# One attention layer of a four-layer gated block: the softmax is divided after the product with the values, not before

## The chip, the cores and the metric

The kernel runs on one core of one Trainium2 chip. The metric is device time in microseconds (us) of one execution. Its engines are called PE (TensorE; PEld is its weight load), DVE (VectorE), ACT (ScalarE), POOL (GpSimd) and SP (the queue that issues the loads); PSUM is the memory that PE writes to, SBUF the on-chip memory that holds everything else.

## What is computed

`reference()` runs four layers over a residual stream x of 2 batches x 1024 tokens x 256 columns. Each layer adds a gated attention and a gated feed-forward block to x. The change touches the attention of layer 1 only (counted from 0). Its 4 heads have 64 columns each; the queries come from x, the keys and values from 77 context rows and from the 1024 tokens themselves:

```
qn = rmsnorm(q, qn_g) * SCALE
kn = rmsnorm(k, kn_g)
attn = jnp.einsum('bhid,bhjd->bhij', qn, kn)
attn = jnp.where(full_mask[:, None, None, :], attn, -jnp.finfo(attn.dtype).max)
attn = jax.nn.softmax(attn, axis=-1)
out = jnp.einsum('bhij,bhjd->bhid', attn, v)
```

## The kernel before

`timeline()` (line 135) writes the order of all work out: it puts each phase of each job into a slot, with a rank inside the slot, and every engine's program walks through the one sorted list and does its share of each phase. So a phase that stands earlier in the list is in front on every engine's queue, and an engine that waits holds up all that is behind it. `plan_...` functions walk through the same list first and hand out buffers and semaphore counts; a `Ring` gives its buffers out in turn, and `Hold.until` says which event frees one.

A batch of layer 1 has 8 tiles of 128 queries. A tile has two `pair1` jobs, one for heads 0 and 1 and one for heads 2 and 3, so there are 16 pairs in a batch and 32 in all; one pair starts in every slot. A pair has five phases:

- phase 0, slot n: PE multiplies queries and keys (line 1420, 8 matmuls of which each head has half) into the two wide PSUM buffers; DVE takes the maximum of the 77 context scores (line 2188), of the 1024 token scores (line 2190) and of both (line 2192), head by head.
- phase 1, slot n: ACT takes the exponentials of the 1024 token scores (line 1801) into an SBUF buffer `H_whole` and of the 77 context scores (line 1804) in `SC`, with their sums; DVE adds the two sums (line 2198), inverts (line 2200), and multiplies the context part (line 2202) and the token part (line 2203) with the inverse. The last one raises `normal`.
- phase 2, slot n+1: PE waits for `normal` of both heads and turns (transposes against an identity, line 1123) the two context parts into one PSUM bank and the first halves of the token parts into two more; ACT copies two of these banks out (lines 1809 and 1812), DVE the third (line 2209).
- phase 3, slot n+1: PE turns the second halves; ACT copies one bank (line 1815), DVE the other (line 2209).
- phase 4, slot n+2: PE multiplies the turned exponentials with the values (line 1455, 4 + 32 matmuls) into the PSUM bank `ops`, in which the output lies turned: rows are the columns of the heads, columns are queries.

After the second pair of a tile, `out1` splits `ops` into a high and a low part (ACT line 1637 in `out_high`, DVE line 1941 in `out_low`), PE projects it (lines 1108 to 1110) and DVE adds it to x (line 1947). Between these, `query1` prepares the queries of later tiles: PE projects (lines 1108 to 1110), ACT copies, DVE normalises (lines 1929, 1917, 1919, 1923), PE turns, DVE multiplies with the gain (line 2169), PE makes the context scores (line 1404) and DVE masks them (lines 2176 and 2179). The turned banks, the projections and the query's results all take their PSUM bank from one ring of three, `small_banks`, so that each has to wait until the bank three takes before has been read.

A slot whose phase 4 belongs to the second pair of a tile is called odd here: it also has `out1`, the projection and the turn of a query. The others, called even, have the context scores of a query. The order in a slot goes by rank: phase 4 (0.05), phase 2 (0.1), `out1` phase 0 (0.15), phase 0 (0.2), phase 3 (0.3), phase 1 (0.4), `out1` phase 1 (0.7), and then the queries, tokens, router and weights (1).

The lines of phase 1 on DVE, as they were:

```
e.wait_ge(*j.ctx_exp[r])
e.tensor_reduce(tn[:, o + 6:o + 7], tn[:, o + 4:o + 6], X_AXIS, ALU.add).then_inc(*steps.next())
e.wait_ge(*steps.at)
e.reciprocal(tn[:, o + 7:o + 8], tn[:, o + 6:o + 7]).then_inc(*steps.next())
e.wait_ge(*steps.at)
e.tensor_scalar(ctx_part, ctx_part, tn[:, o + 7:o + 8], None, ALU.mult)
e.tensor_scalar(pb[:, :], pb[:, :], tn[:, o + 7:o + 8], None, ALU.mult).then_inc(j.normal[r][0], 1)
```

Of the kernel before, what the change touches and what calls it, by code (L numbers as in the profile page):

```python
# [12 lines left out]
P = 128  # L13
# [308 lines left out]
def build_program(nc, A):  # L322
    ctx = ExitStack()
    with ctx:
# [65 lines left out]
        V2 = sb("V2", [KC, 8, 2, 32])  # L390
        V3 = sb("V3", [KC, 512], F32, values23_at)
        ones2 = sb("ones2", [KC, 2, 32])
        kT0 = sb("kT0", [P, 2, B, KC], F32, keys23_at)
        ctxT1 = sb("ctxT1", [P, 2, B * KC], F32, keys23_at + 1248)
        V0 = sb("V0", [KC, B, D], F32, values23_at)
# [435 lines left out]
        def plan_pair1(j, p):  # L831

            if p == 0:
                assert at["summing"] is None
                j.q, j.k1 = at["q1", j.tile], at["k1_at"]
                j.up = [up_ring.take() for _ in range(2)]
                j.wide_free = [j.up[0].free + j.up[1].free, acc_free[0] + acc_free[1]]
                j.tn, j.scored, j.top = tn_ring.take(), [], []
                for _ in range(2):
                    j.scored.append(raised("scored"))  # L840
                    j.top.append(raised("score_max"))
                if j.h == 1:
                    j.q.qT.until(j.scored[1])
            elif p == 1:
                j.pb, j.exp, j.ctx_exp, j.normal = [], [], [], []
                for _ in range(2):
                    j.pb.append(h_ring.take())
                    j.exp.append(raised("score_exp"))
                    j.ctx_exp.append(raised("score_exp"))
                    j.normal.append(raised("p_normal"))  # L850
                for u in j.up:
                    u.until(j.exp[0])
                for i in range(2):
                    acc_free[i] = [j.exp[1]]
                j.tn.until(j.normal[1])
            elif p == 2:
                j.ps4, j.p_turned, j.pT, j.pT_at = [], [], [pT_ring.take(), big_ring.take()], []
                j.pT_words = [j.pT[1].it[3][:, r * 1024:(r + 1) * 1024] for r in range(2)]
                for i in range(3):
                    j.ps4.append(small_banks.take())  # L860
                    j.p_turned.append(raised("p_turned"))
                    j.pT_at.append(raised("pT_moved") if i == 2 else raised("pT_copied"))
                    j.ps4[i].until(j.pT_at[i])
                if j.h == 1:
                    j.q.sc.until(j.p_turned[0])
            elif p == 3:
                for i in range(2):
                    j.ps4.append(small_banks.take())
                    j.p_turned.append(raised("p_turned"))
                    j.pT_at.append(raised("pT_moved") if i == 1 else raised("pT_copied"))  # L870
                    j.ps4[3 + i].until(j.pT_at[3 + i])
                    j.pb[i].until(j.p_turned[3 + i])
            else:
                if j.h == 0:
                    j.q.ops = ops_ring.take()
                j.pv = raised("values_done")
                for i in range(2):
                    j.pT[i].until(j.pv)
                j.q.pv = j.pv

        def plan_out1(j, p):
            if p == 0:
# [236 lines left out]
        def tensor(e):  # L1119
# [51 lines left out]
            for j, p in order:  # L1171
# [238 lines left out]
                elif kind == "pair1":  # L1410
                    c = j.h
                    if p == 0:
                        e.wait_ge(*j.q.qT_at)
                        e.wait_ge(*j.k1)
                        for r in range(2):
                            for t in j.wide_free[r]:
                                e.wait_ge(*t)
                        for n in range(2):
                            for r in range(2):
                                m = e.matmul(wide[r][:, n * BANK:(n + 1) * BANK], j.q.qT.it[64 * r:64 * r + 64, c * P:(c + 1) * P],  # L1420
                                             KT1[64 * r:64 * r + 64, c, n * 512:(n + 1) * 512], start=True, stop=True)
                                if n == 1:
                                    m.then_inc(j.scored[r][0], 1)
                    elif p == 2:
                        e.wait_ge(*j.normal[0])
                        e.wait_ge(*j.normal[1])
                        wait_free(j.ps4[0])
                        for r in range(2):
                            h = 2 * c + r
                            m = turn(j.ps4[0].it[0:KC, r * P:(r + 1) * P], j.q.sc.it[:, h * KC:(h + 1) * KC])  # L1430
                        m.then_inc(j.p_turned[0][0], 1)
                        for r in range(2):
                            wait_free(j.ps4[1 + r])
                            for a in range(4):
                                m = turn(j.ps4[1 + r].it[:, a * P:(a + 1) * P], j.pb[r].it[3][:, a * P:(a + 1) * P])
                            m.then_inc(j.p_turned[1 + r][0], 1)
                    elif p == 3:
                        for r in range(2):
                            wait_free(j.ps4[3 + r])
                            for a in range(4):  # L1440
                                m = turn(j.ps4[3 + r].it[:, a * P:(a + 1) * P], j.pb[r].it[3][:, 512 + a * P:512 + (a + 1) * P])
                            m.then_inc(j.p_turned[3 + r][0], 1)
                    elif p == 4:
                        if c == 0:
                            wait_free(j.q.ops)
                        for i in (0, 1, 2):
                            e.wait_ge(*j.pT_at[i])
                        for blk in (TPB,) + tuple(range(TPB)):
                            if blk == 4:
                                e.wait_ge(*j.pT_at[3])  # L1450
                                e.wait_ge(*j.pT_at[4])
                            kp = P if blk < TPB else KC
                            for r in range(2):
                                src = j.pT[0].it[0:KC, r * P:(r + 1) * P] if blk == TPB else j.pT_words[r][:, blk * P:(blk + 1) * P]
                                m = e.matmul(j.q.ops.it[64 * r:64 * r + 64, c * P:(c + 1) * P],
                                             V1[0:kp, blk, (2 * c + r) * 64:(2 * c + r + 1) * 64], src, start=blk == TPB and c == 0,
                                             stop=blk == TPB - 1, skip_group_check=True)
                        m.then_inc(j.pv[0], 1)
# [154 lines left out]
        def scalar(e):  # L1613
# [25 lines left out]
            for j, p in order:  # L1639
# [155 lines left out]
                elif kind == "pair1":  # L1795
# [10 lines left out]
                    elif p == 2:  # L1806
                        e.wait_ge(*j.p_turned[0])
                        wait_free(j.pT[0])
                        e.activation(j.pT[0].it[0:KC, 0:2 * P], j.ps4[0].it[0:KC, 0:2 * P], ACT.Copy).then_inc(j.pT_at[0][0], 1)
                        e.wait_ge(*j.p_turned[1])  # L1810
                        wait_free(j.pT[1])
                        e.activation(j.pT_words[0][:, 0:512], j.ps4[1].it[:, :], ACT.Copy).then_inc(j.pT_at[1][0], 1)
# [3 lines left out]

                elif kind == "out1":
                    if p == 0:
                        e.wait_ge(*j.q.pv)
                        out_high(j, 2)  # L1820

                elif kind == "router":
# [67 lines left out]
        def vector(e):  # L1890
# [70 lines left out]
            for j, p in order:  # L1961
# [219 lines left out]
                elif kind == "pair1":  # L2181
                    tn = j.tn.it
                    if p == 0:
                        wait_free(j.tn)
                        e.wait_ge(*j.q.sc_at)
                        for r in range(2):
# [4 lines left out]
                            e.wait_ge(*steps.at)  # L2191
                            e.tensor_reduce(tn[:, o + 3:o + 4], tn[:, o:o + 2], X_AXIS, ALU.max, negate=True).then_inc(j.top[r][0], 1)
                    elif p == 1:
                        for r in range(2):
                            h, o = 2 * j.h + r, 8 * r
                            pb, ctx_part = j.pb[r].it[3], j.q.sc.it[:, h * KC:(h + 1) * KC]
                            e.wait_ge(*j.ctx_exp[r])
                            e.tensor_reduce(tn[:, o + 6:o + 7], tn[:, o + 4:o + 6], X_AXIS, ALU.add).then_inc(*steps.next())
                            e.wait_ge(*steps.at)
                            e.reciprocal(tn[:, o + 7:o + 8], tn[:, o + 6:o + 7]).then_inc(*steps.next())  # L2200
                            e.wait_ge(*steps.at)
                            e.tensor_scalar(ctx_part, ctx_part, tn[:, o + 7:o + 8], None, ALU.mult)
                            e.tensor_scalar(pb[:, :], pb[:, :], tn[:, o + 7:o + 8], None, ALU.mult).then_inc(j.normal[r][0], 1)
                    elif p in (2, 3):
                        i = 2 if p == 2 else 4
                        e.wait_ge(*j.p_turned[i])
                        if p == 2:
                            wait_free(j.pT[1])
                        e.tensor_copy(j.pT_words[1][:, (p - 2) * 512:(p - 1) * 512], j.ps4[i].it[:, :]).then_inc(j.pT_at[i][0], 1)  # L2209

                elif kind == "out1":
                    if p == 0:
# [530 lines left out]
```

## Time and profile before

| what | value |
| --- | --- |
| device time, median of 3 runs | 3036.5 us (3034.3 to 3040.74) |
| the profiled execution's own time | 3045.7 us |
| its span, from first to last instruction | 3043.5 us |
| PE busy in the span | 2780.9 us (91%) |
| DVE busy | 1930.9 us (63%) |
| ACT busy | 1310.9 us (43%) |
| DMA, mean | 35 GB/s |

The profile is of one execution; times in it count from the start of its span. A busy PE is not a PE at its peak, since matmuls are pipelined. A row of a chain or a timeline gives the start, the length and the instruction, and in square brackets the time for which the engine had been idle and what ended that. "PEclk" is the clock that PE was granted, as a share of 2.4 GHz: 1.00 or 0.50, or a mean of the two.

### The profile page before, as it was taken

The numbers are of one execution on the slowest core, as the hardware profiler recorded it, in microseconds if no ns is written. First come the engines' busy times: TensorE is split into PE (matmuls) and PEld (weight loads), VectorE is DVE, ScalarE is ACT, GpSimd is POOL, SyncE is SP. The second block draws the span as 40 slices with busy tenths as digits, with TensorE's granted clock in tenths as the row PEclk, the third lists the DMA queues.
The fourth block names the chain that finished last, engine by engine and source line by source line (L and its number), as shares of the span: only waits on it lengthen the run. The fifth ranks groups of instructions, "written<-read, shape, count | busy, mean of one in ns | idle before, by whom it ended". The sixth has DMA issues, their size and how long they took to land.

```text
span 3043.5 us, 44659 instructions
## 1 busy us (share of the span) xinstructions
PE 2780.9 (91%) x16824; PEld 2352.3 (77%) x16824; DVE 1930.9 (63%) x4541; ACT 1310.9 (43%) x2160; POOL 182.7 (6%) x234
## 2 busy tenths in 40 slices
PE   5999999878887999999998788979999999999999
PEld 4788899656665888788886566658887878889998
DVE  5555444578676688878454686775988884543443
ACT  3456455454232434343443442234343434455554
POOL 1000000110022000000101110130000000000000
PEclk9899999899897999999999898989999999999999
DMA  2000112000010111101110000002010110011111
GB/s 89 28 29 29 42 42 85 4 1 1 25 34 20 70 35 42 35 28 49 35 41 1 15 1 19 29 18 77 28 35 28 42 49 22 17 60 50 42 49 42
DMA packets 33807, 105.87 MB, mean 35 GB/s; under 512 B 4220, under 2 KB 8931, under 8 KB 33213
## 3 DMA queue, kind: packets, MB, share of 16 engines
q1 hardware_dynamic: 33597, 103.02, 10.3%
q8 instruction: 138, 2.26, 0.3%
q14 instruction: 72, 0.59, 0.1%
HBM read 100.91 MB, written 2.10 MB: 34 GB/s over the span
## 4 chain that ended last, share of the span: by engine, by line
PE 69%; DVE 23%; issue 4%; ACT 3%; POOL 1%; SPq 0%; DMA 0%; DVEq 0%; ACTq 0%; POOLq 0%
PE wide L1108 12%; PE wide L1109 12%; PE wide L1110 11%; PE wide L1523 10%; PE bank L1123 5%; PE bank L1108 4%; PE bank L1110 3%; PE bank L1109 3%; DVE tiny L2190 2%; PE wide L1420 2%; DVE P L2434 2%; DVE MASK L2435 2%; DVE MASK L2441 1%; DVE P L2443 1%; PE bank L1608 1%
## 5 line engine op out<-in xcount | busy, mean ns | idle before, releaser
L1843 ACT ACTIVATE H_raw<-wide,cols 128x512 f32<-128x512 f32 x544 | 373.6, 688 | 860.0 <-PE wide L1110 859.2
L1523 PE MATMUL wide<-W_raw,H_raw 128*128 128x256 f32 x2176 | 520.9, 383 | 21.8 <-DVE X L2305 21.8
L1108 PE MATMUL wide<-XT_hi,W_hi 128*128 128x512 f32 x1088 | 477.0, 438 | 4.5 <-ACT H_raw L1843 2.2
L1523 PEld LDWEIGHTS wide<-W_raw,H_raw 128*128 128x128 f32 x2176 | 411.9, 191 | 87.0 <-issue 25.2
L1109 PE MATMUL wide<-XT_lo,W_hi 128*128 128x512 f32 x1088 | 430.8, 396 | 0.0
L1110 PE MATMUL wide<-XT_hi,W_lo 128*128 128x512 f32 x1088 | 429.0, 394 | 0.0
L2298 DVE TENSOR_TENSOR H_lo<-H_raw,H_hi 128x512 fp32r<-128x512 f32 x272 | 188.4, 693 | 242.6 <-ACT H_hi L1846 240.9
L1108 PE MATMUL wide<-W_hi,H_hi 128*128 128x256 f32 x1088 | 312.3, 287 | 2.9 <-DVE X L2305 2.9
L1109 PE MATMUL wide<-W_lo,H_hi 128*128 128x256 f32 x1088 | 311.7, 287 | 0.0
L1110 PE MATMUL wide<-W_hi,H_lo 128*128 128x256 f32 x1088 | 311.7, 287 | 0.0
L1110 PEld LDWEIGHTS wide<-XT_hi,W_lo 128*128 128x128 f32 x1088 | 206.5, 190 | 47.8
L2040 DVE TENSOR_TENSOR W_lo<-W_raw,W_hi 128x1024 fp32r<-128x1024 f32 x102 | 124.8, 1224 | 185.2 <-ACT W_hi L1670 184.4
L1108 PEld LDWEIGHTS wide<-XT_hi,W_hi 128*128 128x128 f32 x1088 | 208.3, 191 | 40.9 <-issue 6.4
L1109 PEld LDWEIGHTS wide<-XT_lo,W_hi 128*128 128x128 f32 x1088 | 208.5, 192 | 30.1
L1108 PEld LDWEIGHTS wide<-W_hi,H_hi 128*128 128x128 f32 x1088 | 212.0, 195 | 15.4 <-ACT W_hi L1670 3.3
L1109 PEld LDWEIGHTS wide<-W_lo,H_hi 128*128 128x128 f32 x1088 | 212.1, 195 | 10.0
L1110 PEld LDWEIGHTS wide<-W_hi,H_lo 128*128 128x128 f32 x1088 | 211.8, 195 | 0.0
L1108 PE MATMUL bank<-V_hi,XT_hi 128*128 128x512 f32 (+1 forms) x384 | 157.6, 410 | 23.6 <-DVE W_whole L2209 13.6
L1846 ACT ACTIVATE H_hi<-H_raw 128x512 fp32r<-128x512 f32 x272 | 172.0, 632 | 8.6
L1123 PE MATMUL bank<-ident,P 128*77 128x128 f32 (+1 forms) x752 | 115.2, 296 | 45.1 <-DVE P L1911 25.6
L2465 POOL TENSOR_TENSOR rs<-rs,half 128x4 f32<-128x4 f32 (+2 forms) x57 | 51.5, 903 | 1707.3 <-DVE rs L1906 1707.3
L2305 DVE SCALAR_TENSOR_TENSOR X<-wide,RW,X 128x256 f32<-128x256 f32 x272 | 113.0, 477 | 59.5 <-PE wide L1523 27.5
(294 smaller groups left out, 4988.3 us busy)
## 6 DMA issues: line engine op xcount, KB each, us to landing
W_raw<-in_blocks SPq DMA_DIRECT2D x136, 512.0 KB, 3.5
V_raw<-in_blocks SPq DMA_DIRECT2D x37, 512.0 KB, 3.6
X<-in_x SPq DMA_DIRECT2D x4, 512.0 KB, 6.7
V_whole<-in_up_embed SPq DMA_DIRECT2D x2, 1024.0 KB, 4.8
out<-X SPq DMA_DIRECT2D x4, 512.0 KB, 4.0
P<-in_ctxw SPq DMA_DIRECT2D x5, 256.0 KB, 5.5
rows<-in_rows SPq DMA_DIRECT2D x1, 1024.0 KB, 5.1
P<-in_ctxw SPq DMA_DIRECT2D x5, 128.0 KB, 7.0
```

What stands on the lines that cost most here:

```text
L1108: e.matmul(out, lh, rh, start=first, stop=False, skip_group_check=True)
L1109: e.matmul(out, lh, rl, start=False, stop=False, skip_group_check=True)
L1110: return e.matmul(out, ll, rh, start=False, stop=last, skip_group_check=True)
L1123: return e.transpose(out, in_, ident[0:n, 0:n])
L1420: m = e.matmul(wide[r][:, n * BANK:(n + 1) * BANK], j.q.qT.it[64 * r:64 * r + 64, c * P:(c + 1) * P], KT1[64 * r:64 * r + 64, c, n * 512:( ...
L1523: m = e.matmul(out, raw[:, i * P:(i + 1) * P], j.wd[f // 4].hold.it[2][:, f % 4 * D:(f % 4 + 1) * D], start=f == 0 and i % 2 == 0, stop=f ...
L1843: e.activation(raw[:, :], j.ups[p].it[:, :], ACT.Gelu, bias=bias).then_inc(j.gelu[p][0], 1)
L1846: e.activation(hh[:, :], raw[:, :], ACT.Copy).then_inc(j.hi[p][0], 1)
L2040: e.tensor_tensor(lo[:, :], raw[:, :], hi[:, :].bitcast(F32), ALU.subtract).then_inc(j.lo[0], 1)
L2190: e.tensor_reduce(tn[:, o:o + 1], wide[r][:, :], X_AXIS, ALU.max).then_inc(*steps.next())
L2298: e.tensor_tensor(hl[:, :], raw[:, :], hh[:, :].bitcast(F32), ALU.subtract).then_inc(j.lo[p - 8][0], 1)
L2305: e.scalar_tensor_tensor(X[:, t, :], acc[i // 2][:, i % 2 * D:(i % 2 + 1) * D], RW[:, j.c, i, j.item:j.item + 1], X[:, t, :], ALU.mult, AL ...
```

## The change

The exponentials are no longer multiplied with the inverse of their sums. PE waits for the exponentials themselves (`ctx_exp`), turns the two context parts, then waits for `rs_at` and turns one more 128x128 block: the inverses of the two heads, each spread over 64 columns by a DVE copy, so that the turned block has the layout of `ops`. ACT copies the turned block to SBUF behind the context parts. After the values' product, DVE multiplies its half of `ops` with the block, in place in PSUM, and raises `scaled`, for which `out1` on ACT waits in place of the product's end. The sums of both heads are added and inverted in one instruction each. The blocks (`RS`, a ring of 3) lie in `keys23`, a region of SBUF that layers 0, 2 and 3 use for keys and values.

```diff
+        rs_ring = Ring([sb(f"RS{i}", [P, 2 * P], F32, keys23_at + 1024 * i) for i in range(3)])
...
             elif p == 1:
-                j.pb, j.exp, j.ctx_exp, j.normal = [], [], [], []
+                j.pb, j.exp, j.ctx_exp = [], [], []
...
-                    j.normal.append(raised("p_normal"))
+                j.region, j.rs, j.rs_at = at["keys23"], rs_ring.take(), raised("sums_inverted")
...
-                j.tn.until(j.normal[1])
+                j.tn.until(j.rs_at)
             elif p == 2:
+                j.rsT_at = raised("sums_copied")
...
+                j.ps4[0].until(j.pT_at[0], j.rsT_at)
...
                 j.q.pv = j.pv
+                j.q.scaled = raised("out_scaled")
+                j.rs.until(j.q.scaled)
+                j.scaled = j.q.scaled
+                at["keys23"] = [j.scaled]
...
                     elif p == 2:
-                        e.wait_ge(*j.normal[0])
-                        e.wait_ge(*j.normal[1])
+                        for r in range(2):
+                            e.wait_ge(*j.ctx_exp[r])
                         wait_free(j.ps4[0])
                         for r in range(2):
                             h = 2 * c + r
-                            m = turn(j.ps4[0].it[0:KC, r * P:(r + 1) * P], j.q.sc.it[:, h * KC:(h + 1) * KC])
-                        m.then_inc(j.p_turned[0][0], 1)
+                            turn(j.ps4[0].it[0:KC, r * P:(r + 1) * P], j.q.sc.it[:, h * KC:(h + 1) * KC])
+                        e.wait_ge(*j.rs_at)
+                        turn(j.ps4[0].it[:, 2 * P:3 * P], j.rs.it[:, 0:P]).then_inc(j.p_turned[0][0], 1)
...
                         e.activation(j.pT[0].it[0:KC, 0:2 * P], j.ps4[0].it[0:KC, 0:2 * P], ACT.Copy).then_inc(j.pT_at[0][0], 1)
+                        e.activation(j.rs.it[:, P:2 * P], j.ps4[0].it[:, 2 * P:3 * P], ACT.Copy).then_inc(j.rsT_at[0], 1)
...
                 elif kind == "out1":
                     if p == 0:
-                        e.wait_ge(*j.q.pv)
+                        e.wait_ge(*j.q.scaled)
                         out_high(j, 2)
...
                     elif p == 1:
+                        t2 = tn[:, 0:16].rearrange("p (r k) -> p r k", k=8)
                         for r in range(2):
...
                             e.wait_ge(*j.ctx_exp[r])
...
-                            e.tensor_scalar(ctx_part, ctx_part, tn[:, o + 7:o + 8], None, ALU.mult)
-                            e.tensor_scalar(pb[:, :], pb[:, :], tn[:, o + 7:o + 8], None, ALU.mult).then_inc(j.normal[r][0], 1)
+                        e.tensor_reduce(t2[:, :, 6], t2[:, :, 4:6], X_AXIS, ALU.add).then_inc(*steps.next())
+                        e.wait_ge(*steps.at)
+                        e.reciprocal(t2[:, :, 7], t2[:, :, 6]).then_inc(*steps.next())
+                        wait_free(j.rs)
+                        for t in j.region:
+                            e.wait_ge(*t)
+                        e.wait_ge(*steps.at)
+                        e.tensor_copy(j.rs.it[:, 0:P].rearrange("p (r d) -> p r d", d=64),
+                                      along(t2[:, :, 7], 2, 64)).then_inc(j.rs_at[0], 1)
...
+                    else:
+                        out = j.q.ops.it[:, j.h * P:(j.h + 1) * P]
+                        e.wait_ge(*j.pv)
+                        e.wait_ge(*j.rsT_at)
+                        e.tensor_tensor(out, out, j.rs.it[:, P:2 * P], ALU.mult).then_inc(j.scaled[0], 1)
```

## Rows read from the trace of the kernel before

**Rows 1.** The page, part 4: shares of the chain that ended last, by engine

```profile
PE 69%; DVE 23%; issue 4%; ACT 3%; POOL 1%; SPq 0%; DMA 0%; DVEq 0%; ACTq 0%; POOLq 0%
```

**Rows 2.** Busy by stretch, both batches: stretch, length, PE, PEld, DVE, ACT, POOL, PEclk

```profile
619.00:773.00 154.00, 123.99 (x1054) 91.62 (x1052) 124.49 (x337) 76.67 (x187) 11.63 (x14) 0.94 0.01 1
1697.00:1852.00 155.00, 124.87 (x1057) 91.53 (x1056) 125.11 (x338) 76.88 (x187) 11.63 (x14) 0.94 0.01 1
```

**Rows 3.** Chain of waits, 640 to 680 us: start, length, instruction

```profile
648.67 1.22 DVE tiny L2190
...
651.53 0.61 DVE W_whole L2209
652.27 0.36 PE bank L1108
653.22 2.12 PE bank L1455 x36
...
658.55 1.22 DVE tiny L2190
...
667.80 1.22 DVE tiny L2190
...
672.34 3.29 PE bank L1455 x36
...
679.30 1.22 DVE tiny L2190
```

**Rows 4.** Timeline of one even slot, 661 to 665 us

```profile
661.05 2.20 PE L1455 MATMUL bank<-W_whole,V 128*64 128x128 f32 x32
...
662.80 0.19 ACT L1804 ACTIVATION_READ_ACCUMULATOR SC<-SC,tiny 128x1 f32 x1
663.14 0.15 DVE L2198 TENSOR_REDUCE tiny<-tiny 128x1 f32<-128x2 f32 x1
...
663.52 0.26 DVE L2202 TENSOR_SCALAR SC<-SC,tiny 128x77 f32<-128x77 f32 x1
663.70 0.75 DVE L2203 TENSOR_SCALAR H_whole<-H_whole,tiny 128x1024 f32<-128x1024 f32 x1
664.36 0.47 DVE L2176 TENSOR_TENSOR SC<-bank,maskf 128x308 f32<-128x308 f32 x1
...
664.54 0.41 PE L1123 MATMUL bank<-ident,SC 128*77 128x128 f32 x2 [1.30 <-DVE H_whole L2203]
...
664.80 1.04 PE L1123 MATMUL bank<-ident,H_whole 128*128 128x128 f32 x8
...
666.95 0.22 DVE L2188 TENSOR_REDUCE tiny<-SC 128x1 f32<-128x77 f32 x1
```

**Rows 5.** DVE's groups, 645.2 to 664.3 us: busy us, mean ns

```profile
L2202 DVE TENSOR_SCALAR SC<-SC,tiny 128x77 f32<-128x77 f32 x4 | 1.0, 261 | 0.1
...
L1947 DVE SCALAR_TENSOR_TENSOR X<-bank,tg,X 128x256 f32<-128x256 f32 x1 | 0.5, 478 | 0.0
...
L1923 DVE TENSOR_TENSOR QS<-QS,tiny 128x256 f32<-128x256 f32 x1 | 0.4, 426 | 0.0
L1941 DVE TENSOR_TENSOR OT_lo<-bank,OT_hi 128x256 fp32r<-128x256 f32 x1 | 0.4, 415 | 0.0
```

**Rows 6.** Timeline of three later rounds, 731 to 749 us

```profile
731.31 1.22 DVE L2190 TENSOR_REDUCE tiny<-wide 128x1 f32<-128x1024 f32 x1
...
737.65 0.86 PEld L1123 LDWEIGHTS bank<-ident,H_whole 128*128 128x128 f32 x8 [0.16 <-DVE X L1947]
...
748.25 1.23 PE L1123 MATMUL bank<-ident,H_whole 128*128 128x128 f32 x8 [0.70 <-DVE XT_lo L2065]
```

**Rows 7.** Busy time by stretch around 672 us, columns as in rows 2

```profile
670.00:672.00 2.00, 0.60 (x5) 0.63 (x6) 1.90 (x7) 2.00 (x7) 0.00 (x0) 1.00 0.01 4
...
674.00:676.00 2.00, 2.00 (x18) 1.67 (x15) 0.80 (x3) 0.00 (x0) 1.12 (x2) 0.50 0.04 8
```

**Rows 8.** Timeline at the end of the first batch, 787 us

```profile
786.91 0.38 ACT L1637 ACTIVATE OT_hi<-bank 128x256 fp32r<-128x256 f32 x1 [3.95 <-PE bank L1455]
```

More of the change, by code:

```diff
@@ L2193, in vector @@
                     elif p == 1:
+                        t2 = tn[:, 0:16].rearrange("p (r k) -> p r k", k=8)
                         for r in range(2):
-                            h, o = 2 * j.h + r, 8 * r
-                            pb, ctx_part = j.pb[r].it[3], j.q.sc.it[:, h * KC:(h + 1) * KC]
                             e.wait_ge(*j.ctx_exp[r])
[L2198 to L2201, printed above, removed]
-                            e.tensor_scalar(ctx_part, ctx_part, tn[:, o + 7:o + 8], None, ALU.mult)
-                            e.tensor_scalar(pb[:, :], pb[:, :], tn[:, o + 7:o + 8], None, ALU.mult).then_inc(j.normal[r][0], 1)
+                        e.tensor_reduce(t2[:, :, 6], t2[:, :, 4:6], X_AXIS, ALU.add).then_inc(*steps.next())
[7 more added lines that the diff above has]
+                                      along(t2[:, :, 7], 2, 64)).then_inc(j.rs_at[0], 1)
                     elif p in (2, 3):
```

## The prediction

> **What bounds the kernel now.** I read the page's chain first: PE carries 69% of what ended last and DVE 23% [rows 1]. So a DVE saving counts only where DVE stands in the chain. Next, the busy time of the two stretches in which the pairs run [rows 2]: 154 and 155 us, 309 of the span's 3043.5, PE busy 124 and 125 us, DVE as much. Neither engine is full and both are near it: they take turns. The chain between 648 and 680 us shows how [rows 3]. I call the time from the first maximum (L2190) of one pair to the first maximum of the next a round. Two kinds alternate.
>
> *Rounds out of an even slot* (658.55 to 667.80, 9.25 us [rows 3]). The timeline [rows 4] shows PE through with the product with the values at 661.05 + 2.20 = 663.25, then idle 1.30 us for DVE's last normalising multiply (663.70 + 0.75 = 664.45); the turns begin at 664.54. What that multiply waits for is the end of ACT's last exponential, 662.80 + 0.19 = 662.99.
>
> *Rounds out of an odd slot* (648.67 to 658.55, 9.88 us [rows 3]). DVE's second copy of turned exponentials (L2209, 651.53) frees the PSUM bank that the query's projection waits for (652.27); behind it the product with the values (653.22 + 2.12) ends at 655.34, after DVE is done. Here PE is late by itself, and normalising costs nothing.
>
> Each batch has 15 rounds and a tail. Rounds 0-1, 2-3, 4-5, 6-7 and 8-9 are of the first kind (five); 3-4, 5-6, 7-8, 9-10 and 13-14 of the second (five). In three (1-2, 11-12, 12-13) PE has the exponentials but waits for a bank that DVE frees in work queued behind the normalising: the residual 0.16 us, the low half of x 0.70 us [rows 6]. In two (10-11 and 14-15) DVE is busy throughout, with statistics or weights: the maximum at 731.31 follows with no idle time [rows 6].
>
> **The change, part by part.**
>
> *DVE before the turns.* Removed per pair: one addition, one reciprocal, two multiplies of 77 and two of 1024 columns. Left on the path behind 662.99: addition and reciprocal, 663.52 - 663.14 = 0.38 us as they stand in the trace [rows 4], and a new copy of 128x128. It has no row; a multiply of 77 columns takes 0.261 us, one of 256 takes 0.426 [rows 5]. I take 0.28, nearest to the 77 columns, with 0.26 and 0.43 as ends. So the copy starts at 662.99 + 0.05 + 0.38 = 663.42 (0.05 is my allowance for the wait) and ends at 663.70; PE follows 0.09 later, as it followed the multiply (664.45 to 664.54), at 663.79. The two context turns are done by then: 663.25 + 0.26 (664.54 to 664.80 for two [rows 4]) = 663.51. One more turn of 0.13, and the turns of the token parts start at 663.92 where they started at 664.80: **0.88 us earlier**; with the copy at its ends 0.90 or 0.73.
>
> Is DVE ready for the next maximum, then due at 667.80 - 0.88 = 666.92? From L2176 (664.36) to the end of L2188 (666.95 + 0.22) it works 2.81 us [rows 4]. L2176 overlapped the end of the multiply by 0.09, so it now starts at 663.42 + 0.28 - 0.09 = 663.61, **0.75 earlier**; 2.81 and the new scaling (0.28, below) give 666.70. It fits, with 0.2 us to spare.
>
> *The Trainium skill* would price the copy lower ("VectorE: DVE Perf Modes", the section on the TRN2 errata): 58 cycles and one per column from SBUF, 186 cycles or 0.19 us at 0.96 GHz, an estimate; it also warns that many narrow operations each pay a fixed latency. By that formula 77 columns take 0.14 us, and the row shows 0.261; the measurement decides. With 0.19 the sum would be some 2 us better (0.09 us in 22 places).
>
> *PE.* 32 more turns, 0.13 us each. In rounds of the second kind PE is the bound and they lengthen each by 0.13.
>
> *DVE's scaling of the output*, 32 times, 128x128 from PSUM and SBUF into PSUM. From PSUM into SBUF 256 columns take 0.415 us [rows 5]; half of that, with the fixed part that the 77 columns show, is 0.28. Ends 0.26 and 0.48 (L1947 [rows 5]); that DVE writes into PSUM is in no row, see the rivals. It stands first in its slot on DVE and waits for the product with the values; behind it are the copy L2209, `out_low` and the maxima. But L2209 waits for turns that PE starts only after that product, and four turns and a bank later; in odd slots DVE arrives at about 665.3 (L2176 from 663.61, then some 1.7 us of query work), long after 663.25. So it hides, except in the two DVE-bound rounds, where it costs 0.28.
>
> *ACT* copies 128 more columns per pair (0.38 us for 256 [rows 8], so about 0.28) between copies that PE awaits; ACT is busy half the time [rows 2], and the bank is next written by the second turns, some 2 us later: nothing. `out_high` now waits for `scaled` instead of the product; behind it on ACT are the copy L1815 and the exponentials. In an odd slot the scaling ends near 665.6 and `out_high` near 666.1, and L1815 waits for the second turns, which PE starts after the scores, so when the next maximum is due, at 666.9: nothing, with some 0.8 us to spare. At the end of a batch nothing covers it: `out_high` starts when the product ends (786.91 [rows 8]) and comes 0.28 and two hand-overs later, 0.45.
>
> No DMA moves, SP and POOL issue what they issued, and the wait for `keys23` is over long before (its last users are other layers).
>
> *The sum for one batch*: 5 x -0.88 = -4.40; 5 x +0.13 = +0.65; three bank-bound rounds at -0.75 = -2.25; two DVE-bound at -0.75 + 0.28 = -0.94; the tail -0.88 + 0.45 = -0.43. Together -7.37, two batches **-14.7 us**. With both new DVE operations at their dear ends it is -14.7 + 22 x 0.15 (all but the second kind) + 6 x 0.20 (DVE-bound and tails) = -10.2; at the cheap ends -15.3. The profiled execution ran 3045.7 us, of which 3043.5 are the span; it is 9.2 above the median 3036.5, from which I subtract: **3021.8 us**, in round numbers 3022.
>
> *The clock* is the largest unknown. PE's pause ahead of the query is followed in some slots by a stretch at the lower of its two levels, 1.2 GHz: 0.60 of 2 us busy at 670, then a granted clock of 0.50 at 674 [rows 7]. The product then takes 3.29 for 2.12 us and the round 679.30 - 667.80 = 11.50 for 9.88 [rows 3]: 1.62 us more. Of the eight rounds of this kind with a query in them (3-4 to 9-10 in both batches) four are low. The pause stays as it is, so I take four again; none would make -21.2, all eight -8.2.
>
> **The rivals.** About 6 us (0.2%) is what can be told from no change.
>
> 1. *The clock stays high* (10%). For: the pause of 1.30 us in even slots [rows 4] shrinks to some 0.3. Against: the low stretches followed the odd slots' pause, which stays. -21 us or better: 3015 or less.
> 2. *The clock falls behind every odd pause, and the copy is dear* (10%). For: the phase between pauses and falls shifts with shorter rounds. -10.2 + 6.5 = -3.7: 3033.
> 3. *The turned reciprocals hold PE as long as the normalising did* (5%), if the copy, which reads one number 64 times over, takes about 1.2 us in place of 0.28. Then both kinds give +0.13 (1.30), the bank-bound rounds nothing, the two DVE-bound ones their scaling (0.56) and the tail 0.45: +2.3 a batch, 3041. Against: the rows of narrow operations [rows 5].
> 4. *Slower: DVE's write into PSUM* (5%), the one operation with no like in the trace. The scaling has 0.2 us to spare in odd slots and over 1 us in even ones. At 2 us each, 1.72 over my price, the first kind comes to -0.88 + 1.72 - 0.2 = +0.64, the second stays at +0.13, the bank-bound ones at most lose their gain, the DVE-bound ones come to -0.75 + 2.0 = +1.25 and the tail to -0.88 + 2.17 = +1.29: 3.2 + 0.65 + 0 + 2.5 + 1.29 = 7.6 a batch, +15: 3052. From about 1.5 us each on, the change is slower by more than can be missed. Against: reading 256 columns from PSUM takes 0.415 [rows 5].
>
> **How the numbers follow.** My forecast, with its own spread of the clock and the copy (-8 to -21), has the other 70%: 3022 us. The range takes rival 1 and most of 2, and 2 us for the medians: 3011 to 3034. Faster by over 0.2%: the forecast and rival 1, 0.80; same: rivals 2 and 3, 0.15; slower: 0.05.
>
> **What would show it.** Right: the multiplies L2202 and L2203 are gone and PE's idle time ahead of the turns, 1.30 us in even slots, is some 0.3, ended by a DVE copy of about 0.28; even rounds near 8.4 us, odd ones near 10.0; the pairs' stretches 147 us for 154. Wrong: a copy or scaling over 0.5 us, DVE idle ahead of the scaling with `out_low` late, ACT's L1815 waiting behind `out_high`, or more stretches at 0.50 behind the odd pauses.

## The result, and the profile after

| what | before | after |
| --- | --- | --- |
| device time, median | 3036.62 us (3034.3 to 3040.74, 4 runs) | 3018.94 us (3014.2 to 3024.82, 4 runs) |
| ratio to before | | 0.9941, 95% interval 0.9921 to 0.9962 |
| span of the profiled execution | 3043.5 us | 3022.6 us |
| DVE busy in that span | 1930.9 us | 1882.5 us |

The change is 17.7 us faster; 3022 had been forecast, in a range of 3011 to 3034. Beside later experiments the same kernel was timed and profiled again: 3021.12 us (3014.85 to 3026.8, 6 runs) against 3045.22 for before, ratio 0.9918, interval 0.9899 to 0.9937.

The busy time by stretch answers [rows 2] (same columns). From the first maximum of pair 0 to that of pair 15 it is 147 us for 154: DVE lost 23 us of work and PE gained 2.5.

```profile
616.00:763.00 147.00, 126.52 (x1069) 91.80 (x1067) 101.46 (x275) 78.55 (x202) 11.65 (x14) 0.95 0.01 1
1681.00:1828.00 147.00, 126.59 (x1071) 91.97 (x1067) 101.33 (x275) 78.33 (x202) 11.81 (x15) 0.95 0.00 1
```

What PE waited for between 616 and 775 us of each profile, in the first batch, summed by releaser (total us, times, longest), first before, then after. The normalising multiplies (L2203) held PE for 16.3 us, of which 5.9 were the start of the batch. In their place stand ACT's last exponential (L1812) at the start, with 4.6, and the copy of the reciprocals (L2213) with 2.2; of its nine waits, one (0.25) belongs to the last pair, whose wait before lies behind 775 us. The wait of the odd slots, for the bank that DVE's second copy frees (L2209, now L2220), is the same to the tenth.

```profile
PE bank L1123 <- DVE H_whole L2203: 16.3, 9, 5.9
PE bank L1108 <- DVE W_whole L2209: 6.8, 4, 1.7
```

```profile
PE bank L1115 <- DVE W_whole L2220: 6.8, 4, 1.7
PE bank L1130 <- ACT SC L1812: 4.6, 1, 4.6
...
PE bank L1130 <- DVE RS L2213: 2.2, 9, 0.3
```

The timeline of one even slot after the change answers [rows 4].

```profile
656.47 2.20 PE L1463 MATMUL bank<-W_whole,V 128*64 128x128 f32 x32
...
658.23 0.19 ACT L1812 ACTIVATION_READ_ACCUMULATOR SC<-SC,tiny 128x1 f32 x1
658.52 0.16 DVE L2206 TENSOR_REDUCE tiny<-tiny 128x2 f32<-128x4 f32 x1 [1.09 <-ACT SC L1812]
...
658.60 0.44 PE L1130 MATMUL bank<-ident,SC 128*77 128x128 f32 x2
658.72 0.17 DVE L2208 RECIPROCAL tiny<-tiny 128x2 f32<-128x2 f32 x1
659.01 0.23 DVE L2213 COPY RS<-tiny 128x128 f32<-128x128 f32 x1
659.16 0.47 DVE L2185 TENSOR_TENSOR SC<-bank,maskf 128x308 f32<-128x308 f32 x1
...
659.30 0.33 PE L1130 MATMUL bank<-ident,RS 128*128 128x128 f32 x1 [0.25 <-DVE RS L2213]
...
659.46 1.04 PE L1130 MATMUL bank<-ident,H_whole 128*128 128x128 f32 x8
...
660.81 0.29 DVE L2225 TENSOR_TENSOR bank<-bank,RS 128x128 f32<-128x128 f32 x1
...
662.45 1.23 DVE L2199 TENSOR_REDUCE tiny<-wide 128x1 f32<-128x1024 f32 x1 [0.29 <-PE wide L1427]
```

The exponentials end at 658.23 + 0.19 = 658.42 and the token turns start at 659.46: 1.04 us, where before it was 664.80 - 662.99 = 1.81. PE now waits 0.25 us, for the copy. The scaling L2225 starts long after the product has ended (658.67), so it hides; it ends 1.35 us ahead of the next maximum, and DVE is idle for 0.29 before that. In the other kind of slot DVE waits for the product ahead of the scaling, and then again for the next copy's bank (0.35 us at 650.70, 1.05 at 652.05), so it delays nothing there either. The new operations over the whole run, in DVE's groups (busy, mean ns, idle before), answer [rows 5]:

```profile
L2225 DVE TENSOR_TENSOR bank<-bank,RS 128x128 f32<-128x128 f32 x32 | 9.5, 296 | 11.3 <-PE bank L1463 11.3
...
L2213 DVE COPY RS<-tiny 128x128 f32<-128x128 f32 x32 | 7.3, 227 | 4.1
```

The chain of waits between 640 and 680 us answers [rows 3]: an odd round is 653.98 - 643.99 = 9.99 us, an even one 662.47 - 653.98 = 8.49, the next odd one 9.99 again. The bank (L2220 to L1115) still stands in the odd one.

```profile
643.99 1.22 DVE tiny L2199
...
646.85 0.61 DVE W_whole L2220
...
647.59 0.36 PE bank L1115
...
648.54 2.12 PE bank L1463 x36
...
653.98 1.22 DVE tiny L2199
...
662.47 1.22 DVE tiny L2199
...
672.46 1.22 DVE tiny L2199
```

At the end of the batch the scaling has no cover: the product ends at 774.93, and `out_high` starts at 775.31 instead of with the product's end (before: 784.95 + 1.92 = 786.87, then 786.91 [rows 8]).

```profile
774.98 0.30 DVE L2225 TENSOR_TENSOR bank<-bank,RS 128x128 f32<-128x128 f32 x1 [1.44 <-PE bank L1463]
775.31 0.38 ACT L1645 ACTIVATE OT_hi<-bank 128x256 fp32r<-128x256 f32 x1 [4.26 <-DVE bank L2225]
```

Two odd rounds a batch still hold a stretch at the low clock in this profile, 9-10 and 13-14; the stretch behind the pause in 9-10:

```profile
704.00:706.00 2.00, 2.00 (x22) 2.00 (x24) 1.62 (x6) 0.66 (x2) 0.13 (x1) 0.55 0.00 0
```

### The profile page after: what moved, and what is told of

Read it like the earlier page. It is cut to its first block, busy times and chain, and to the rows that moved or that the text cites. A ratio compares the mean times of both kernels' runs of the same rounds, so it can differ in the third digit from the quotient of the medians.

```text
span 3022.6 us, 44755 instructions
## 1 busy us (share of the span) xinstructions
PE 2776.1 (92%) x16856; PEld 2348.1 (78%) x16856; DVE 1882.5 (62%) x4413; ACT 1317.0 (44%) x2192; POOL 183.9 (6%) x234
## 4 chain that ended last, share of the span: by engine, by line
PE 69%; DVE 21%; issue 5%; ACT 4%; POOL 1%; DMA 0%; SPq 0%; DVEq 0%; ACTq 0%; POOLq 0%
PE wide L1115 12%; PE wide L1116 11%; PE wide L1117 11%; PE wide L1531 10%; PE bank L1130 5%; PE bank L1115 4%; PE bank L1117 3%; PE bank L1116 3%; PE wide L1427 2%; DVE P L2450 2%; DVE MASK L2451 2%; DVE tiny L2199 2%; DVE P L2459 1%; DVE MASK L2457 1%; PE bank L1616 1%
## 5 line engine op out<-in xcount | busy, mean ns | idle before, releaser
L1115 PE MATMUL wide<-XT_hi,W_hi 128*128 128x512 f32 x1088 | 477.4, 439 | 5.9 <-ACT H_raw L1852 2.2
L1115 PE MATMUL wide<-W_hi,H_hi 128*128 128x256 f32 x1088 | 311.0, 286 | 2.9 <-DVE X L2321 2.9
L1115 PEld LDWEIGHTS wide<-XT_hi,W_hi 128*128 128x128 f32 x1088 | 208.5, 192 | 41.8 <-issue 7.4
L2049 DVE TENSOR_TENSOR W_lo<-W_raw,W_hi 128x1024 fp32r<-128x1024 f32 x102 | 124.9, 1224 | 185.4 <-ACT W_hi L1678 184.5
L1115 PEld LDWEIGHTS wide<-W_hi,H_hi 128*128 128x128 f32 x1088 | 211.0, 194 | 15.4 <-ACT W_hi L1678 3.3
L1115 PE MATMUL bank<-V_hi,XT_hi 128*128 128x512 f32 (+1 forms) x384 | 158.2, 412 | 23.5 <-DVE W_whole L2220 13.5
```

Source lines behind the costliest of these rows:

```text
L1115: e.matmul(out, lh, rh, start=first, stop=False, skip_group_check=True)
L2049: e.tensor_tensor(lo[:, :], raw[:, :], hi[:, :].bitcast(F32), ALU.subtract).then_inc(j.lo[0], 1)
```

## The experiments

The executions of one kernel spread over 6 to 12 us (the ranges above), but the length of a round at the high clock repeats to 0.02 us from one profile of the changed kernel to the other. So a single profile shows what an edit does to a round, and the times of kernels that ran once say little. For all kernels: an even round (4-5), an odd round (the high-clock ones of 3-4 to 9-10), how many of the eight odd rounds with a query hold a stretch at the low clock (such a round is 1.4 to 1.7 us longer, with a mean granted clock of 0.85), and the 15 rounds of each batch, all from the starts of the first maxima.

| kernel | even | odd | with a low stretch, of 8 | 15 rounds, batch 0 / 1 |
| --- | --- | --- | --- | --- |
| before | 9.25 | 9.88 | 4 | 154.0 / 154.2 |
| changed | 8.49 | 9.99 | 2 | 146.7 / 146.7 |
| changed, second profile | 8.49 | 9.99 | 2 | 146.8 / 146.6 |
| delay | 9.09 | 9.99 | 3 | 151.1 / 154.0 |
| behind | 9.45 | 10.29 | 3 | 159.7 / 158.3 |
| noscale | 8.48 | 9.99 | 2 | 144.8 / 146.2 |
| hoist | 8.41 | 9.99 | 3 | 147.7 / 146.0 |
| late | 8.44 | 9.99 | 4 | 148.5 / 148.7 |
| act2 | 8.48 | 9.25 | 0 | 141.1 / 140.6 |
| act2_res | 8.48 | 8.85 | 0 | 140.4 / 140.9 |
| before_act2_res | 9.25 | 9.38 | 0 | 148.5 / 149.7 |
| best | 8.02 | 8.89 | 0 | 137.6 / 136.9 |
| best2 | 8.03 | 8.19 | 0 | 133.2 / 132.7 |

**delay: one multiply back in front of the copy.**

```diff
+                        pb = j.pb[1].it[3]
+                        e.tensor_scalar(pb[:, :], pb[:, :], 1.0, None, ALU.mult)
                         e.tensor_reduce(t2[:, :, 6], t2[:, :, 4:6], X_AXIS, ALU.add)
```

> The changed kernel with one DVE multiply of 1024 columns by 1.0 put back ahead of the addition of the sums, so in front of the copy that PE waits for. If the gain came from taking DVE's normalising out of the path between the exponentials and the turns (my theory), rounds out of even slots go from 8.48 back to 9.15 to 9.25 us and rounds out of odd slots stay at 9.99; the bank-bound rounds gain 0.6 each; some 12 us in all over both batches. Rival, DVE's total load sets both kinds of round: odd rounds also get 0.4 us or more longer. Rival, the gain was the clock: neither kind of round moves by more than 0.1 at the high clock.

Even rounds 9.09, odd ones 9.99 (one execution 3037.2 us beside 3043.6 for before). PE's wait for the copy in an even slot went from 0.25 to 0.85:

```profile
658.32 0.33 PE L1130 MATMUL bank<-ident,RS 128*128 128x128 f32 x1 [0.85 <-DVE RS L2215]
```

The multiply with a constant started 0.60 us ahead of the addition (the even rounds are longer by just that, 0.06 less than expected), and nothing reached the odd ones. Both rivals fall.

**behind: DVE work that no turn waits for.**

```diff
                                       along(t2[:, :, 7], 2, 64)).then_inc(j.rs_at[0], 1)
+                        e.tensor_reduce(tn[:, 5:6], j.pb[1].it[3][:, :], X_AXIS, ALU.max).then_inc(j.extra[0], 1)
```

> The changed kernel with 1.22 us of useless DVE work (a maximum over the second head's 1024 exponentials) right behind the copy of the reciprocals, where no turn waits for it. If DVE's work counts by what it delays (the query's masking, whose bank the second token turns need; in odd slots the residual, whose bank the context turns need), even rounds go from 8.48 to about 9.4 and odd ones from 9.99 to about 10.35. If only the wait of PE for the normalising counted and not DVE's work behind it: both stay. If DVE's sum of work were the bound: +1.22 in both.

9.45 and 10.29. Two rows of the timeline name what the work delayed, the context turns of an odd slot and the second token turns of an even one:

```profile
649.96 0.41 PE L1130 MATMUL bank<-ident,SC 128*77 128x128 f32 x2 [0.26 <-DVE X L1956]
...
660.15 0.66 PE L1130 MATMUL bank<-ident,H_whole 128*128 128x128 f32 x4 [0.75 <-DVE SC L2185]
```

So DVE's place in the round counts, not its sum: 1.22 us of the same work cost 0.96 in one kind of slot and 0.30 in the other, through banks freed later.

**noscale: without the scaling.** DVE's phase 4 is taken out and `j.q.scaled = j.pv`, so the output of layer 1's attention stays undivided.

> The changed kernel without DVE's scaling of the output (the output of layer 1's attention stays undivided; the reciprocals are still made, turned and copied). If the scaling hides as I worked out, only the two DVE-bound rounds (10-11 and 14-15) lose 0.29 us each and the tail 0.35, and plain even and odd rounds stay at 8.48 and 9.99: about -2 us in all. Rival, DVE's load sets the even rounds: they lose 0.29 each as well, 8.2, and the sum is -5 us or more.

Plain rounds stayed at 8.48 and 9.99. The DVE-bound rounds lost 0.2 each (10-11: 10.05 to 9.84, 14-15: 11.87 to 11.67). From the first maximum of the last pair to the output's projection it took 12.74 us (763.19 to 775.93) for 13.09 (763.17 to 776.26, the second row here), so the tail pays 0.35, as expected:

```profile
775.93 0.36 PE L1115 MATMUL bank<-V_hi,OT_hi 128*128 128x256 f32 x1 [0.99 <-ACT OT_hi L1645]
```

```profile
776.26 0.36 PE L1115 MATMUL bank<-V_hi,OT_hi 128*128 128x256 f32 x1 [1.32 <-ACT OT_hi L1645]
```

The scaling costs what DVE adds at those three places, and nothing elsewhere. (One execution, 3027.7 us: one execution cannot show so small a difference.)

**hoist: two finished waits moved.**

```diff
+                        wait_free(j.rs)
+                        for t in j.region:
+                            e.wait_ge(*t)
...
                         e.reciprocal(t2[:, :, 7], t2[:, :, 6]).then_inc(*steps.next())
-                        wait_free(j.rs)
-                        for t in j.region:
-                            e.wait_ge(*t)
```

> The changed kernel with DVE's two waits that are long over (for the buffer RS and for its region of SBUF) moved from between the reciprocal and the copy to ahead of the addition. The copy starts 0.29 us after the reciprocal started where the multiply of before followed 0.18 after it. If the waits that DVE steps over there cost this, the copy comes 0.1 earlier and even rounds go from 8.48 to 8.38, odd ones stay at 9.99. Rival, the gap is the copy's own start (its operand with two dimensions): both stay.

Even rounds 8.41, odd ones 9.99. The copy starts 0.20 after the reciprocal, where it was 0.29:

```profile
663.35 0.17 DVE L2211 RECIPROCAL tiny<-tiny 128x2 f32<-128x2 f32 x1
...
663.55 0.23 DVE L2213 COPY RS<-tiny 128x128 f32<-128x128 f32 x1
```

**late: the reciprocals are turned last.**

```diff
-                        e.wait_ge(*j.rs_at)
-                        turn(j.ps4[0].it[:, 2 * P:3 * P], j.rs.it[:, 0:P]).then_inc(j.p_turned[0][0], 1)
...
+                        m.then_inc(j.p_turned[0][0], 1)
...
                             m.then_inc(j.p_turned[1 + r][0], 1)
+                        e.wait_ge(*j.rs_at)
+                        e.wait_ge(*j.pT_at[0])
+                        turn(j.ps4[0].it[:, 2 * P:3 * P], j.rs.it[:, 0:P]).then_inc(j.rs_turned[0], 1)
```

> The changed kernel with the turn of the reciprocals behind the eight turns of the token parts, with a semaphore of its own and ACT's copy of it behind the copy of the first token bank. If PE's wait for DVE's copy is what is left on the path in even slots (0.60 us from the end of the two context turns to the first token turn), the turns start 0.6 earlier, but DVE has only 0.29 us to spare ahead of the next maximum: even rounds 8.48 to 8.2, odd rounds 9.99 unchanged, some 3 us in all. Rival, DVE is already the bound in even slots (its sum of work): 8.48 stays. Rival, PE alone is the bound: even rounds fall by the full 0.6 to 7.9.

8.44: only 0.05 won, and 0.3 expected. The wait moved to the second token turns, whose bank is freed by the masking of the query's scores, which DVE does behind the copy:

```profile
656.88 0.66 PE L1130 MATMUL bank<-ident,H_whole 128*128 128x128 f32 x4 [0.19 <-DVE SC L2188]
```

**act2 and act2_res: the odd slots' bank.** In act2 ACT makes the second copy of the second halves for the first pair of each tile; act2_res also puts the residual ahead of phase 1.

```diff
                         e.activation(j.pT_words[0][:, 512:1024], j.ps4[3].it[:, :], ACT.Copy).then_inc(j.pT_at[3][0], 1)
+                        if j.h == 0:
+                            e.wait_ge(*j.p_turned[4])
+                            e.activation(j.pT_words[1][:, 512:1024], j.ps4[4].it[:, :], ACT.Copy).then_inc(j.pT_at[4][0], 1)
```

```diff
-            put(at0 + 3, 0.7, job, 1)
+            put(at0 + 3, 0.35, job, 1)
```

> The changed kernel with the second copy of the second halves given from DVE to ACT in odd slots (first pair of each tile). If odd rounds are bound by the PSUM bank that DVE frees with this copy (my reading), the query's projection starts some 1.6 us earlier, the product ends 1.6 earlier, and the turns then wait for the exponentials and the copy of the reciprocals: odd rounds 9.99 to about 8.8, even ones stay at 8.48; with PE's pause ahead of the query gone, no odd round is followed by the low clock, 1.6 us each for four rounds: -12 to -18 us in all. Rival, ACT becomes the bound: the second head's exponentials, 0.34 us later, and the rest of ACT's queue make even rounds longer as well, odd ones 9.6 or more. Rival on the clock: the low stretches do not depend on this pause and stay as many.

> ACT's second copy in odd slots as before, and the residual of the tile's output (which frees the bank that the next context turns are written to) ahead of the addition of the sums in DVE's order, rank 0.35 for 0.7; PE's and ACT's order stay. If PE's 1.01 us wait ahead of the context turns in odd slots is for this residual, as the waits have it, the token turns start some 0.65 earlier and odd rounds go from 9.25 to about 8.6; even ones stay at 8.48. Rival, the exponentials bound the odd round, ACT being later by its extra copy: 9.25 falls by 0.2 at most.

act2: odd rounds 9.25 (8.8 expected), none of the eight with a low stretch, one execution 3012.6 us. The wait ahead of the query is gone, and the next one shows, for a bank that the residual frees:

```profile
647.62 0.41 PE L1130 MATMUL bank<-ident,SC 128*77 128x128 f32 x2 [1.01 <-DVE X L1959]
```

act2_res: 8.85 (8.6 expected), 2999.7 us, even rounds unmoved in both. So it was that bank, and then that residual.

**before_act2_res: the same two edits on the kernel before.**

> The kernel before, its normalising kept, with ACT's second copy in odd slots and the residual ahead of the addition. If normalising costs nothing in odd slots only because the bank holds PE up for longer, freeing the bank uncovers it: odd rounds fall from 9.88 to some 9.5 to 9.6 and no further (the changed kernel with the same edits has 8.85), even ones stay at 9.25. Rival, normalising does not matter in odd slots at all: they fall to 8.8 or 8.9 here too.

Odd rounds 9.38, 0.53 longer than in the changed kernel with the same edits, and PE waits for the multiply in an odd slot too:

```profile
649.59 0.41 PE L1123 MATMUL bank<-ident,SC 128*77 128x128 f32 x2 [1.10 <-DVE H_whole L2206]
```

The first half of the expectation was too slow by 0.1 to 0.2, the point holds: normalising was free in odd slots only under the cover of the bank.

**best and best2: the edits together.** best has late, hoist and act2_res, and the masking at rank 0.35; best2 has the query's gain there too.

```diff
-                small(Job("query1", 4, tile=t, b=b), at0 - 5)
+                job = Job("query1", 4, tile=t, b=b)
+                for p in range(4):
+                    put(at0 - 5 + p, 0.35 if p >= 2 else 1, job, p)
```

> All together: the turned reciprocals behind the token turns, DVE's finished waits ahead of the addition, ACT's second copy in odd slots, the residual (odd slots) and the masking of the query's context scores (even slots) ahead of the addition of the sums in DVE's order, both at rank 0.35. The turns then wait for the exponentials alone. If my reading of both kinds of round holds: even rounds 8.1, odd rounds 8.4, no low clock behind the odd slots, the pairs' 15 rounds some 134 to 136 us a batch where the changed kernel has 146.7, and the whole 20 to 25 us faster than the changed kernel (2994 to 3000 us, ratio to before 0.986 to 0.988). Rival, ACT or DVE is the next bound: even 8.4, odd 8.6 or more, and 10 us or less to win.

> The combined kernel (best) with one more edit: the query's multiplication with its gain (DVE, odd slots), which frees the bank that PE waits 0.48 us for between the context turns and the token turns, also at rank 0.35, ahead of the addition of the sums. If the waits are read right, odd rounds go from 8.90 to about 8.25 and even ones stay at 8.02: 5 to 6 us less than best in all. Rival, the exponentials (ACT, one copy later in odd slots) are already the bound: 8.90 falls by 0.2 at most.

best: 3004.31 us (3000.97 to 3009.59, 4 runs), ratio to before 0.9875, interval 0.9854 to 0.9897. The ratio lies in the expected range, the time 4 us above its own, beside a kernel before that took 3043.56 us in this series. Even rounds 8.02, odd ones 8.89, half a microsecond over what was expected, for one more bank:

```profile
648.82 1.09 PE L1132 MATMUL bank<-ident,H_whole 128*128 128x128 f32 x8 [0.48 <-DVE QT L2186]
```

best2: odd rounds 8.19, as expected; 2998.87 us (2994.71 to 3001.52, 5 runs), ratio to before 0.9846, interval 0.9828 to 0.9864. Beside it the changed kernel ran in 3021.12, so best2 takes another 22 us. Its two stretches:

```profile
613.00:746.00 133.00, 121.59 (x1067) 90.79 (x1067) 97.25 (x268) 82.35 (x209) 11.64 (x14) 0.96 0.01 1
1671.00:1804.00 133.00, 122.07 (x1071) 90.69 (x1067) 96.86 (x267) 82.06 (x210) 12.01 (x15) 0.96 0.01 1
```

**The changed kernel again.**

> The changed kernel unaltered, beside the kernel before and the combined one on the same chip, with a second profile. Expected by every theory: even rounds 8.48, odd rounds 9.99 at the high clock, to 0.02; ratio to before 0.992 to 0.996. If the low clock behind the odd pauses is a matter of where the pauses fall in a run, other odd rounds are low than in the first profile (there 9-10 and 13-14 in both batches); if it belongs to particular rounds, the same ones are.

Rounds as expected, the ratio (0.9918) just below the expected 0.992; the same odd rounds were low, 9-10 and 13-14 in both batches. Two profiles do not decide between the two readings; in hoist, whose even rounds are 0.08 us shorter, of those with a query it was 5-6 and 7-8 in one batch and 9-10 in the other.

## Why the prediction was right

The mechanism was right; the terms of the sum were too large by a sixth, and the clock gave more than the gap. That the median came within 3 us of the forecast is in part luck: the terms as measured make -12.5 us, so 3024 without the clock. Each term for one batch, at the same clock:

| term | forecast | measured |
| --- | --- | --- |
| even rounds, 5 | -0.88 each | -0.77 (9.25 or 9.26 to 8.49) |
| odd rounds, 5 | +0.13 | +0.11 (9.88 to 9.99) |
| bank-bound rounds, 3 | -0.75 | -0.64 (10.74 to 10.10) |
| DVE-bound, 10-11 | -0.47 | -0.44 |
| DVE-bound, 14-15 | -0.47 | -0.19 |
| tail | -0.43 | -0.40 |
| sum | -7.37 | -3.85 + 0.55 - 1.92 - 0.44 - 0.19 - 0.40 = -6.25 |

*DVE before the turns.* The copy took 0.23 us, under my cheap end of 0.26. But the path to it was mis-sized by more: I took 0.05 for the wait and 0.38 from the start of the addition to the start of the copy, as the trace of before had it; it is 0.10 (658.52 - 658.42) and 0.49 (659.01 - 658.52). The step that failed is taking the spacing of two instructions over while putting waits between them: hoist got 0.09 of it back (0.29 to 0.20). 0.05 + 0.11 too little, 0.05 too much for the copy, make the 0.11 by which even and bank-bound rounds miss; PE's turn of the reciprocals followed as reckoned.

*The Trainium skill* had the copy at 0.19 us ("VectorE: DVE Perf Modes", the section on the TRN2 errata), an estimate at one cycle per column. The row there divides the columns by a perf-mode factor, which I left at one, and the section itself says that the row comes out too low for a single operation. The trace has 0.227, between that and my 0.28: for this copy the formula misses by 0.04, for the 77 columns of [rows 5] it missed by 0.12.

*The scaling*, 0.296 us for 0.28, hides where I said; where it doesn't, noscale has 0.20 a round and 0.35 in the tail, for 0.28 and 0.45. That the tail's -0.40 comes so near the forecast -0.43 is luck between two errors: 0.77 for 0.88 won ahead of the turns, 0.35 for 0.45 paid for the scaling. For the tail the clock has to be taken out first: it shortened by 14.76 (773.10 to 787.86) - 13.09 = 1.67, of which 1.27 are its sixteen turns, 3.27 us at the low clock in the profile of before and 2.00 after; that leaves the 0.40.

```profile
779.57 3.27 PE L1123 MATMUL bank<-ident,H_whole 128*128 128x128 f32 x16
```

```profile
768.89 2.00 PE L1130 MATMUL bank<-ident,H_whole 128*128 128x128 f32 x16
```

*Round 14-15* has a term that I left out: DVE's next work there, the low parts of two weight blocks of the feed-forward (L2040, now L2049), now waits for ACT's high part (0.16 us idle at 756.74), a wait that the normalising had covered. It started 5.82 us after the first maximum (761.04) before and 5.44 (751.30) after: 0.38 won of 0.75, and 0.20 given to the scaling.

```profile
766.86 2.36 DVE L2040 TENSOR_TENSOR V_lo<-V_raw,V_hi 128x1024 fp32r<-128x1024 f32 x2
```

```profile
756.74 2.36 DVE L2049 TENSOR_TENSOR V_lo<-V_raw,V_hi 128x1024 fp32r<-128x1024 f32 x2 [0.16 <-ACT V_hi L1678]
```

*The clock.* I took four low rounds of the eight with a query again. In the profile they are two. Counted over the rounds from 1-2 on (11-12 and 13-14 fall low at times too; 0-1 is low in part in every profile), each batch had three with a low stretch before and has two after, which is 1.6 us a batch; the tails got 1.27 and 1.32 (sixteen turns each). So of the two stretches with their tails, 154.03 - 146.73 + 1.67 = 9.0 and 9.2, about 12.5 are the change (twice the 6.25) and 5.7 the clock; the rest of the 20.9 us between the two spans lies in stages that the change does not touch. That the clock will give this much in every execution is not shown; how many of the eight rounds with a query fall low varies from profile to profile, two to four, in kernels that all keep the pause.

*The rivals.* The turned reciprocals do not hold PE (0.25 us), DVE's write into PSUM is not dear, and the clock did not fall behind every odd pause. Rival 1 came half true: fewer low rounds, but the odd slots' pause, 1.69 us, stayed, and low rounds with it.

## What to carry to other kernels

When a wait is taken off the path, look up at once who is next to free what the waiting engine needs: here it was three PSUM banks in turn, freed by DVE work that only stood late in its queue. Freeing these banks earlier, together with the later turn of the reciprocals and the hoisted waits, was worth 22 us, about as much as the change itself (18 us at first, 24 in the series in which best2 ran). A saving that costs or wins "nothing" in one kind of slot may only be covered there: take the cover away and price it again (0.53 us in the odd slots here). And price a dependent pair of instructions with the waits that will stand between them, and the low-clock stretches of the profile apart from the rounds.

## What was not expected of the hardware

Waits that are long over are not free between two dependent instructions on DVE: the pair's spacing was 0.29 us with two such waits between them and 0.20 without.

DVE's multiplication from PSUM into the same PSUM bank, in no row of before, took 0.296 us for 128x128, 0.016 over what I had reckoned from the 0.415 for 256 columns read from PSUM, without a price for the write. The copy that reads one number 64 times over took 0.227, less than a multiply of 77 columns (0.261).

The low clock goes with the odd slots' pause. In the eight profiles where PE waits 1.7 us ahead of the query, 23 of 64 such rounds held a low stretch (1.4 to 1.7 us each); in the five where the pause is gone, none of 40, two being 0.35 us longer than the rest at a granted clock of 1.00. These five kernels also give a copy to ACT, so that the pause by itself brings the low clock is likely but not shown. Why one odd round falls and the next does not, and what brings the low round 13-14, which stayed in best2 (11.33), remains open.
